# Image edges cleared by ScalarE ahead of its upper filters, and routing terms and group deviations kept in an accumulator bank, in an attention and conditional convolution kernel

### What is the reference?

```
x = x + attention(group_norm(x))      # linear attention: RMS norms, qkv projection, softmaxes of q and k,
                                      # context = k v, out = context q, output projection
x = x + cond_conv(group_norm(x))      # 3x3 convolution whose filters are mixed per image

def cond_conv(x, expert_weight, rconv_w, rconv_b, fc_w, fc_b):
    pooled = mean of x over a 4x4 grid of cells
    y = relu(einsum('bcij,rc->brij', pooled, rconv_w) + rconv_b).reshape(b, -1)   # 16*16 = 256 terms
    r = sigmoid(relu(y @ fc_w.T + fc_b)).reshape(b, 3, 128)
    w = einsum('bkc,kocij->bocij', r, expert_weight)                              # filters of each image
    return conv(x, w, padding 1)
```

### What does the change do?

ScalarE clears the edge columns in two operations, one for the left and one for the right copies, directly ahead of the upper filters; upper and low shifted copies lie in one tile for that. GpSimd's four operations are gone. The routing terms after the bias (`route_y`) and the squared deviations of the group means (`dev_sq`) live in the bank `ps_stat` instead of in SBUF; TensorE may write that bank again only when the routing sums have been read. The deviations are computed from the group means in the bank and not from their negated copy, and come ahead of it.

```diff
-        zeros = sb("zeros", [128, H])
+        zeros = sb("zeros", [128, 2 * H])
...
-        dev_sq = sb("dev_sq", [128, 2])
...
-        route_y = sb("route_y", [128, RF + 1])
...
-        left_hi = [sb(f"left_hi{p}", [128, H, W], F32R) for p in range(2)]
-        left_lo = [sb(f"left_lo{p}", [128, H, W], F32R) for p in range(2)]
-        right_hi = [sb(f"right_hi{p}", [128, H, W], F32R) for p in range(2)]
-        right_lo = [sb(f"right_lo{p}", [128, H, W], F32R) for p in range(2)]
+        left = [sb(f"left{p}", [128, 2, H, W], F32R) for p in range(2)]
+        right = [sb(f"right{p}", [128, 2, H, W], F32R) for p in range(2)]
+        left_hi, left_lo = ([left[p][:, k, :, :] for p in range(2)] for k in range(2))
+        right_hi, right_lo = ([right[p][:, k, :, :] for p in range(2)] for k in range(2))
...
+        dev_sq = ps_stat[:, 4:6]
...
+        route_y = ps_stat[:, 0:RF + 1]
...
-            nc.gpsimd.memset(route_y[:, RF:RF + 1], 1.0)
...
-            def image_edges(b, p):
-                pool.wait_ge(shifted[p], 32 * (b - p) + 64)
-                for img, column in ((left_hi, 0), (left_lo, 0), (right_hi, W - 1), (right_lo, W - 1)):
-                    last = nc.gpsimd.tensor_tensor(img[p][:, :, column:column + 1], zeros[:, :].unsqueeze(2), zeros[:, :].unsqueeze(2), ALU.add)
-                last.then_inc(edges_done, 1)
...
-                do(image_edges, t, p, 5)
...
+            def image_edges(b, p):
+                act.wait_ge(shifted[p], 32 * (b - p) + 64)
+                blank = zeros[:, :].rearrange("p (k h w) -> p k h w", k=2, w=1)
+                nc.scalar.activation(left[p][:, :, :, 0:1], blank, ACT.Copy)
+                nc.scalar.activation(right[p][:, :, :, W - 1:W], blank, ACT.Copy).then_inc(edges_done, 1)
...
+                do(image_edges, t, p, 4)
                 do(filters_high, t, p, 4)
...
             def differences(j, p):
-                dve.wait_ge(nmean_done, j + 1)
+                dve.wait_ge(gmean_ps, j + 1)
+                if past(j, 1):
+                    dve.wait_ge(dev_sq_done, j)
                 c = columns(j)
-                v.tensor_tensor(dev[:, c], meanvar[:, c, 0], nmean[p][:, c], ALU.add).then_inc(dev_done, 1)
+                v.tensor_tensor(dev[:, c], meanvar[:, c, 0], ps_stat[:, c], ALU.subtract).then_inc(dev_done, 1)
...
+                if not past(b, 1):
+                    v.memset(route_y[:, RF:RF + 1], 1.0)
...
-                    last = v.scalar_tensor_tensor(route_terms[:, k, :], route_y[:, :], 0.0, fc[:, k, :], ALU.max, ALU.mult,
+                    last = v.scalar_tensor_tensor(route_terms[:, k, :], route_y, 0.0, fc[:, k, :], ALU.max, ALU.mult,
...
+                turn(differences, t, p, 0)
                 turn(means, t, p, 0)
                 do(k_sums, t, p, 2)
-                turn(differences, t, p, 0)
...
                 if past(j, GAP + 1):
-                    pe.wait_ge(route_y_done, j - GAP)
+                    pe.wait_ge(route_sum_done, j - GAP)
...
                 if turns > GAP:
-                    pe.wait_ge(route_y_done, turns - GAP)
+                    pe.wait_ge(route_sum_done, turns - GAP)
                 for _ in range(IDLE_PRODUCTS[place][t]):
-                    mm(ps_stat[:, 256:512], wqk_hi[:, 0:128], wqk_hi[:, :], start=True, stop=True)
+                    mm(ps_stat[:, 258:512], wqk_hi[:, 0:128], wqk_hi[:, 0:254], start=True, stop=True)
```

More of the change, by code:

```diff
@@ L396, in flat @@
             def flat(img):
-                return img[:, :, :].bitcast(F32).rearrange("p h w -> p (h w)")
+                return img.bitcast(F32).rearrange("p h w -> p (h w)")
             def shift_images(b, p):
                 sp.wait_ge(img_hi_done, b + 1)
-                sp.dma_start(flat(left_hi[p])[:, 1:N], flat(img_hi[p])[:, 0:N - 1]).then_inc(shifted[p], 16)
-                sp.dma_start(flat(right_hi[p])[:, 0:N - 1], flat(img_hi[p])[:, 1:N]).then_inc(shifted[p], 16)
+                sp.dma_start(flat(left_hi[p])[:, 1:N], flat(img_hi[p][:, :, :])[:, 0:N - 1]).then_inc(shifted[p], 16)
+                sp.dma_start(flat(right_hi[p])[:, 0:N - 1], flat(img_hi[p][:, :, :])[:, 1:N]).then_inc(shifted[p], 16)
                 sp.wait_ge(img_lo_done, b + 1)
-                sp.dma_start(flat(left_lo[p])[:, 1:N], flat(img_lo[p])[:, 0:N - 1]).then_inc(shifted[p], 16)
-                sp.dma_start(flat(right_lo[p])[:, 0:N - 1], flat(img_lo[p])[:, 1:N]).then_inc(shifted[p], 16)
+                sp.dma_start(flat(left_lo[p])[:, 1:N], flat(img_lo[p][:, :, :])[:, 0:N - 1]).then_inc(shifted[p], 16)
+                sp.dma_start(flat(right_lo[p])[:, 0:N - 1], flat(img_lo[p][:, :, :])[:, 1:N]).then_inc(shifted[p], 16)
             def load_constants():
@@ L780, in constants @@
                 v.tensor_copy(wout_t[:, :], ps_att[:, 0:C])
-                v.tensor_copy(memv_t[:, :], ps_att[0:MEM, 128:256])
+                v.tensor_copy(memv_t[:, :], ps_att[0:MEM, 384:512])
                 v.tensor_scalar(bias_share[:, :], bias_raw[:, :], 1.0 / HEADS, None, ALU.mult)
@@ L796, in memory_mix @@
                 dve.wait_ge(setup_pe, 5)
-                v.tensor_copy(mem_mix[:, :], ps_att[:, 128:256]).then_inc(setup_dve, 1)
+                v.tensor_copy(mem_mix[:, :], ps_att[:, 256:384]).then_inc(setup_dve, 1)
             def gn1_stats(b, p):
@@ L1169, in constants @@
                 tr(ps_att[:, 0:C], wout_raw[:, :], ident[:, :])
-                tr(ps_att[0:MEM, 128:256], mem_c[:, 1, :], ident[:, :]).then_inc(setup_pe, 1)
+                tr(ps_att[0:MEM, 384:512], mem_c[:, 1, :], ident[:, :]).then_inc(setup_pe, 1)
                 pe.wait_ge(gvar_done, 1)
@@ L1183, in memory_mix @@
                 pe.wait_ge(setup_dve, 6)
-                mm(ps_att[:, 128:256], mem_context[:, :], wout_t[:, :], start=True, stop=True).then_inc(setup_pe, 1)
+                mm(ps_att[:, 256:384], mem_context[:, :], wout_t[:, :], start=True, stop=True).then_inc(setup_pe, 1)
             def expert_transpose(n):
```

### What does the profiler show before the change?

One profiled execution on the slowest core, in us unless ns is written; L12 is line 12 of the kernel. 1 busy time (PEld: TensorE's weight loads), 2 busy tenths in 40 slices (PEclk: granted clock), 3 DMA queues, 4 the chain that ended last, 5 costly groups with the idle time before them and its releaser, 6 DMA issues.

```text
span 439.2 us, 8966 instructions
## 1 busy us (share of the span) xinstructions
PE 414.9 (94%) x2575; PEld 360.5 (82%) x2575; DVE 359.6 (82%) x778; ACT 303.1 (69%) x942; POOL 262.4 (60%) x245
## 2 busy tenths in 40 slices
PE   6888798999999999999999999999999999999987
PEld 5887687978888788979898888879798988778777
DVE  4574989798998989898989999898989798997540
ACT  2586685769695887868695959778686968654131
POOL 4646465749394957768494948576584849252330
PEclk8699998999999999999999999999999999999999
DMA  6420224324435151626253351606262422424331
GB/s 191 182 98 2 96 98 147 143 95 171 166 128 209 65 229 43 242 96 241 96 198 140 126 208 57 261 16 239 95 239 96 180 108 96 193 96 193 142 147 48
DMA packets 19078, 61.64 MB, mean 140 GB/s; under 512 B 3025, under 2 KB 4321, under 8 KB 19041
## 3 DMA queue, kind: packets, MB, share of 16 engines
q1 hardware_dynamic: 19040, 61.21, 37.0%
HBM read 19.29 MB, written 8.39 MB: 63 GB/s over the span
## 4 chain that ended last, share of the span: by engine, by line
PE 42%; DVE 22%; issue 16%; ACT 13%; POOL 3%; DMA 3%; DVEq 1%; ACTq 0%; SPq 0%
PE ps_conv L1357 15%; PE ps_y L1289 6%; PE ps_att L1257 5%; DVE w_full L1089 4%; ACT expert_raw L694 4%; DVE q_exp L912 3%; DMA xa<-in_x_dram 3%; DVE route_terms L1043 3%; PE ps_y L1279 3%; POOL w_lo L544 2%; ACT qk L608 2%; ACT squares L581 2%; PE ps_qkv L1238 2%; ACT x_hi L598 2%; PE ps_qkv L1239 2%
## 5 line engine op out<-in xcount | busy, mean ns | idle before, releaser
L608 ACT ACTIVATE qk<-ps_qkv,scale 128x256 f32<-128x256 f32 x128 | 54.3, 470 | 8.0 <-PE ps_qkv L1240 4.3
L700 ACT ACTIVATE w_hi<-w_full 128x1152 fp32r<-128x1152 f32 x16 | 18.7, 1168 | 54.7 <-DVE w_full L1095 54.7
L551 POOL TENSOR_TENSOR left_hi<-zeros 128x32 fp32r<-128x32 f32 x16 | 8.5, 529 | 79.8 <-DMA right_lo<-img_lo 79.8
L544 POOL TENSOR_TENSOR w_lo<-w_full,w_hi 128x1152 fp32r<-128x1152 f32 x16 | 42.7, 2670 | 12.9 <-ACT w_hi L700 8.0
L499 POOL TENSOR_TENSOR x_lo<-x,x_hi 128x1024 fp32r<-128x1024 f32 x16 | 38.4, 2397 | 14.1 <-ACT x_hi L598 14.1
L1238 PE MATMUL ps_qkv<-wqk_hi,x_hi 128*128 128x256 f32 x128 | 41.5, 324 | 1.8 <-ACT qk L608 1.8
L525 POOL TENSOR_TENSOR scale<-ssq,minus_half 128x8 f32<-128x8 f32 x16 | 26.2, 1638 | 28.4 <-DVE ssq L970 28.4
L667 ACT ACTIVATE y_scaled<-ps_y 128x128 f32<-128x128 f32 x128 | 33.3, 292 | 12.0 <-PE ps_y L1289 12.0
L1357 PE MATMUL ps_conv<-img_hi,w_hi 128*128 128x512 f32 (+1 forms) x96 | 37.4, 404 | 3.7 <-POOL w_lo L544 2.1
L1357 PE MATMUL ps_conv<-left_lo,w_hi 128*128 128x512 f32 (+2 forms) x96 | 40.6, 424 | 0.0
L1357 PE MATMUL ps_conv<-right_hi,w_hi 128*128 128x512 f32 (+2 forms) x96 | 38.0, 397 | 0.0
(11 more groups left out here) (176 smaller groups left out, 1342.5 us busy)
## 6 DMA issues: line engine op xcount, KB each, us to landing
xa<-in_x_dram SPq DMA_DIRECT2D x16, 512.0 KB, 4.0
xb<-in_x_dram SPq DMA_DIRECT2D x16, 512.0 KB, 4.7
left_hi<-img_hi SPq DMA_DIRECT2D x16, 511.5 KB, 3.0
right_hi<-img_hi SPq DMA_DIRECT2D x16, 511.5 KB, 4.1
left_lo<-img_lo SPq DMA_DIRECT2D x16, 511.5 KB, 2.9
right_lo<-img_lo SPq DMA_DIRECT2D x16, 511.5 KB, 3.7
out_dram<-expert_raw SPq DMA_DIRECT2D x15, 512.0 KB, 2.9
expert_raw<-_conv_expert_weight_dram SPq DMA_DIRECT2D x1, 1728.0 KB, 9.1
```

The source lines that it names most:

```text
L544: nc.gpsimd.tensor_tensor(w_lo[p][:, :, :].rearrange("p t o -> p (t o)"), w_full[:, :], w_hi[p][:, :, :].bitcast(F32).rearrange("p t o -> ...
L608: nc.scalar.activation(qk[:, t, :], ps_qkv[t % 2][:, 0:QK], ACT.Copy, scale=scale1[:, t:t + 1]).then_inc(qkv_done, 1)
```

### How long did it take before?

| | |
|---|---|
| time, median of 3 runs | 441.21 us (437.83 to 441.52) |
| profiled execution, its own time | 440.93 us |
| span of the profile | 439.2 us |
| mean granted clock of TensorE | 0.984 |
| TensorE matmuls busy | 414.9 us (94%) |
| VectorE busy | 359.6 us (82%) |
| ScalarE busy | 303.1 us (69%) |
| GpSimd busy | 262.4 us (60%) |

### What did the forecast say?

TensorE, busy for 94% of the span between the first and last steps, was taken to bound the kernel. Terms of -1.2, +1.25 and +0.5 summed to +0.6 us: 441.8 us, no change, between 438.4 and 445.2.

### Faster or slower?

About level: a run takes 0.48% less time than it did.

| | before | after |
|---|---|---|
| time, median of 22 runs each | 440.61 us | 437.57 us |
| ratio, interval of 95% | | 0.9952 (0.9933 to 0.9971) |
| profiled execution, its own time | 440.93 us | 440.25 us |
| span | 439.2 us | 438.5 us |

The account below looks back on a forecast made before the run.

Parts of the forecast that it names:

- The bank: Routing products read from an accumulator bank: lose the 0.07 us GpSimd costs each, pay about as much for slower reads: 0.
- The deviations: Reordered squared deviations on VectorE: save nothing where VectorE is busy anyway.
- The edges in the middle: Low filters start earlier with edges on ScalarE; some five steps of sixteen win 0.25 us each, 1.2 us in all.
- The edges at the end: Last image's upper filters wait behind the shifted images' landing: 1.25 us later; the convolution before may add some tenths.
- The release: Later release of the accumulator bank: costs 0.5 us together with the last but one convolution.
- The strongest way to be slower: ScalarE's wait for four transfers delays upper filters and exponentials, 0.35 us in each of 14 steps: 447 us.

Follow-up runs that it names:

- the second profile: The changed kernel run again without any edit, against the kernel before: 438.10 us against 440.45, ratio 0.9955 (0.9930 to 0.9980).

### Why was the prediction wrong?

The prediction was 441.8 us, no change, with a range from 438.4 to 445.2; the kernel took 437.57 us, ratio 0.9952 (0.9933 to 0.9971). The main cause of the gain is the part that was priced at zero: the routing terms and the squared deviations in the accumulator bank. Alone, with the edges left on GpSimd, they gave 0.9916 (0.9885 to 0.9948), that is 2.3 to 5.1 us. The edges on ScalarE alone gave 1.0022 (0.9990 to 1.0053), nothing. Among runs at full granted clock the bank alone won 2.2 us (435.74 against 437.93, medians of three and four runs) and the routing terms alone 2.1 (435.85, five runs), so at equal clock nearly all of it is the routing terms.

**The bank: the step that failed.** The prediction set what GpSimd's work costs each routing operation (0.49 us on average against 0.42 undisturbed) against a slower read from the bank, priced at "about as much", and called the sum 0. The wait was real; the slower read, for which no row stood, cost almost nothing. Over all routing operations, first before, then after (min/median/max in ns):

```profile
L1043 DVE SCALAR_TENSOR_TENSOR route_terms<-route_y,fc x48: 414/419/1032, 60.8 to 416.4; 128x257 f32<-128x257 f32 x48
```

```profile
L1048 DVE SCALAR_TENSOR_TENSOR route_terms<-ps_stat,fc x48: 419/422/429, 59.9 to 413.1; 128x257 f32<-128x257 f32 x48
```

The median rose by 3 ns; the longest fell from 1032 to 429, and the mean from 488 to 423. One such wait in the middle, the first routing operation beside a GpSimd operation, before and then after:

```profile
205.69 1.20 POOL L492 TENSOR_SCALAR x<-xa,rstd,shift 128x1024 f32<-128x1024 f32 x1 [0.24 <-POOL shift L483]
...
206.50 0.67 DVE L1043 SCALAR_TENSOR_TENSOR route_terms<-route_y,fc 128x257 f32<-128x257 f32 x1
```

```profile
203.71 1.20 POOL L493 TENSOR_SCALAR x<-xa,rstd,shift 128x1024 f32<-128x1024 f32 x1 [0.24 <-POOL shift L484]
...
204.53 0.43 DVE L1048 SCALAR_TENSOR_TENSOR route_terms<-ps_stat,fc 128x257 f32<-128x257 f32 x1
```

The routing operations stand in a chain (routing, gate, filters, upper filters, low filters, convolution), so an operation that is 65 ns shorter on average, three times a step, can bring that chain forward. With the routing terms alone in the bank, the 13 steps of the middle took 310.17 us and not 311.31, and the kernel 0.9944 (0.9916 to 0.9972) of its time. By which link the gain reaches TensorE is not shown: in that run TensorE waited for low filters in the middle for 1.7 us, before for 1.2. Nor does a run separate the routing terms in the bank from what comes with them, the bank's later release and discarded products of 254 instead of 256 columns.

The Trainium skill, "VectorE: DVE Perf Modes", section "The TRN2 errata — SBUF-src ops pay a fixed extra latency per instruction", gives VectorE a fixed 58 cycles from SBUF and 120 from the accumulator; at its 0.96 GHz that is an estimated 65 ns more for each operation. The rows above, with one input in the bank and the other in SBUF, show 3 ns; the measurement decides.

**The deviations: priced at nothing as well.** The prediction said that they "save nothing where VectorE is busy anyway", which looked only at the middle. In the second image's step, before the pipeline is full, the addition of the squared deviations took 1.82 us beside a GpSimd multiplication and held up the group variances. Before:

```profile
34.45 1.90 POOL L511 TENSOR_TENSOR x_nt<-x_nt,scale 128x1024 f32<-128x1024 f32 x1
...
34.54 1.82 DVE L843 TENSOR_TENSOR spread<-dev_sq,meanvar 128x1 f32<-128x1 f32 x1
```

After, beside the same multiplication:

```profile
34.05 1.90 POOL L512 TENSOR_TENSOR x_nt<-x_nt,scale 128x1024 f32<-128x1024 f32 x1
...
34.09 0.16 DVE L846 TENSOR_TENSOR spread<-ps_stat,meanvar 128x1 f32<-128x1 f32 x1
...
34.37 1.72 DVE L952 SCALAR_TENSOR_TENSOR mix_base<-mem_mix,mem_scale,bias_share 128x128 f32<-128x128 f32 x1
```

The wait did not vanish: the next VectorE operation with both inputs in SBUF (`mix_base`, 0.34 us before) took it over. That is why only 0.5 to 0.6 us of 1.7 were won: the step from the second to the third variance took 17.60 us with the routing terms alone in the bank and 17.12 with both, and it went from 18.62 to 18.03 with the change, both at a clock of 0.79 in the first 24 us. With the deviations alone in the bank the kernel took the same time (0.9994, 0.9972 to 1.0016): in that profile the 13 steps of the middle were 1.4 us longer, which is not explained.

The deviations may have a second part, by the clock. In the profiles of the three kernels that leave them in SBUF the granted clock fell between 24 and 96 us. Before and with the edges alone it was 0.93 from 72 to 96 us; with the routing terms alone it was 0.93 from 24 to 48 us, and there the fall lies right at TensorE's wait for the addition:

```profile
34.45 0.45 PE L1219 MATMUL ps_stat<-spread,group_avg 128*128 128x1 f32 x2 [1.66 <-DVE spread L844]
```

One matmul with 256 columns (L1242) took 0.28 us just before this wait and 0.41 us behind it. In the five profiles with the deviations in the bank the clock was 1.00 from 24 to 96 us. Over all runs the mean clock of the span was 0.988 or less in 33 of 66 runs of the three kernels and in 9 of 54 of the five. That fits, but no run separates cause and chance, and before, the same wait (1.65 us) was not followed by a fall at that place.

In the Trainium skill, "SBUF — State Buffer", section "Who interferes with whom", a VectorE instruction with two SBUF inputs contends with a GpSimd instruction that reads SBUF, one with at most one SBUF input, outside the modes that use both ports, does not, and the order of issue decides which of the two is blocked. The traces agree. The addition, issued 0.09 us behind GpSimd's multiplication, ended with it (36.36 and 36.35); with one input in the bank it took 0.16 us. Routing operations and addition each became short only in the kernels that had moved their own input.

**The edges in the middle: right in mechanism and total.** The prediction gave them 1.2 us, from low filters delayed by GpSimd's slow edge operation (1.23 us beside VectorE). With the edges alone on ScalarE the 13 steps took 309.87 us, 1.4 less, and TensorE's waits for low filters in them, 1.2 us before, were gone. The split was another: three waits of 0.35 to 0.41 us, not five of 0.25. In the step that the prediction read, the slow operation was the second of four, so the edges did not end with it at 192.71; two more followed (192.66 and 192.85), and the low filters started at 193.05, 0.63 us behind the end of the upper ones. In the step shown after they start 0.22 us behind it, so they had been about 0.4 us late and not 0.3.

**The edges at the end: right in mechanism and size, but for the clock.** The last upper filters wait for the landing of the shifted images, and TensorE is idle for 2.4 us ahead of the last convolution, not 1.37; 1.68 and not 0.91 ahead of the one before. From the fourteenth image's upper filters to the sixteenth's it took 41.26 and 41.22 us in two profiles against 39.40. Predicted were 1.25 us for the last convolution and 0.5 for the one before it and for the later release of the bank, 1.75 in all; measured 1.8 to 1.9. The release has no share in that: with the bank alone these stretches stayed as before (39.43 us, and 16.67 from the sixteenth image's filters to the end, against 39.40 and 16.65). Not foreseen was the clock: in one of the two profiles of the change it fell behind the longer idle time, and the last stretch took 18.06 us and not 16.66. Where the edges of the last two images were cleared behind the upper filters, all of it was gone (39.30 us), and the kernel took 0.9890 (0.9860 to 0.9920) of the time before, against 0.9952 for the change as it is.

**The strongest way to be slower did not happen.** It was that ScalarE's wait for the four transfers holds up the upper filters and the exponentials behind them in most steps, which would have given 447 us. It would have needed shifted images that land later than the filters are ready. In the first profile of the change ScalarE began the edges of the second to the fourteenth image 0.8 to 1.3 us before the upper filters, in time that it had spent waiting for the filters before.

**The sum.** The change in the stretches, leaving out the falls of the clock: 13 steps of the middle -2.5 us (-3.1 in the second profile), the step from the second to the third variance -0.6, end +1.9: -1.2 to -1.8 us, near the lower edge of what the ratio allows (-1.3 to -3.0). The bank alone won 3.7 us by its ratio (2.3 to 5.1): its profile shows 1.7 in the middle and about 0.5 in that early step, together the 2.2 of the runs at full clock. The other 3 us by which its span is shorter (434.0 against 439.2) lie ahead of the fifth variance, where the profile of before has the lower clock (0.79 in the first 24 us, 0.93 from 72 to 96). Over all runs the kernel before had a mean granted clock of 0.988 or less in 13 of 23 runs, the bank alone in 1 of 6. With so few runs it is not shown that the bank is what makes the difference.

### What carries over to other kernels?

Put a price on a slower access only from a row that shows it; here an accumulator operand cost VectorE 3 ns and took away waits of up to 1.7 us. Beside a busy GpSimd, compare minimum and maximum of each VectorE group with two SBUF inputs, and check whether a wait that is removed from one such operation is passed on to the next. Where the granted clock differs from run to run, compare runs of the same clock too: here that turned 3.7 us into 2.2. In an in-order queue that moves a small operation with a DMA wait ahead of a large one, look at the last steps by themselves: what hides under other work in the middle is bare at the end.

### What was not expected of the hardware?

The granted clock differed between executions of the same program. In the first 24 us it was 0.79 and 0.86 for the changed kernel and 1.00 for the one that clears the last two images' edges behind the upper filters, which is the same program up to its last steps. Ahead of the last convolution the same idle time of TensorE (2.44 and 2.48 us) was followed in one profile by a clock of 0.68 in 4 us, a mixture of the two levels of 1.2 and 2.4 GHz, and an end of 18.06 us, in the other by 1.00 and 16.66 us. With the edges alone it fell too (to 0.60, end 18.25); in the five profiles whose idle time there was about 1.4 us it did not. Three profiles with the long idle time and five with the short are too few to say how often it falls; where it does, it costs 1.4 to 1.6 us. The kernel with the short idle time and the faster middle also had the narrowest times (434.62 to 436.13, six runs), which fits but does not show that the clock makes the spread of the others.
